# Attention scores as 64-row by 512-column products: keys of two heads side by side, zeros in each other's rows

### What is the reference?

```python
q = (x1 @ Wq).reshape(B, N, H, hd).transpose(0, 2, 1, 3)   # H = 4, hd = 32
k = (x1 @ Wk).reshape(B, N, H, hd).transpose(0, 2, 1, 3)
v = (x1 @ Wv).reshape(B, N, H, hd).transpose(0, 2, 1, 3)
scores = jnp.einsum('bhnd,bhmd->bhnm', q, k) / np.sqrt(hd).astype(np.float32)
scores = jnp.where(adjacency[None, None] > 0, scores, jnp.float32(-1000000000.0))
attn = jax.nn.softmax(scores, axis=-1)
o = jnp.einsum('bhnm,bhmd->bhnd', attn, v)
```

### What does the change do?

The keys are kept in a tile with two slots per batch: slot 0 has the rows of the even head of each pair and zeros in the rows of the odd one, slot 1 the other way round. The zeros come from a factor per partition (`in_pair`, 1 or 0) in the instruction that splits the keys, so ScalarE and VectorE each run it once per slot. A score product then takes the 64 rows of two heads by the 512 columns of both slots, and fills one bank. The first half of a query tile is the mask and high·high, the second half the other two products; the second no longer waits for the first by a semaphore. The banks of the scores swap from unit to unit, and q and k land in the pair that the first query tile of their unit does not use; so that tile's first half waits for the high parts only, its second half for the low ones. Heads now lie in their natural order. A few small tiles move in memory.

```diff
-            k_ = [sb(f"k_{n}", [P, UW], F32R, ctx) for n in ("hi", "lo")]
+            kb = [sb(f"kb_{n}", [P, UB, 2, T], F32R, blocks_ctx) for n in ("hi", "lo")]
...
+            def bank_of(par, s):
+                return 2 * ((s + par) % 2)
...
+            def q_bank(par):
+                return ps[:, bank_of(1 - par, 2), :]
+
+            def k_bank(par):
+                return ps[:, bank_of(1 - par, 2) + 1, :]
...
-                        nc.scalar.activation(k_[0][:], ps[:, 1, :], ACT.Copy).then_inc(k_hi.sem, 1)
+                        for slot in range(2):
+                            nc.scalar.activation(kb[0][:, :, slot, :], k_bank(par).rearrange("p (b c) -> p b c", b=UB),
+                                                 ACT.Copy, scale=in_pair[:, slot:slot + 1]).then_inc(k_hi.sem, 1)
...
-                        nc.vector.tensor_tensor(k_[1][:], ps[:, 1, :], k_[0][:].bitcast(F32),
-                                                ALU.subtract).then_inc(k_lo.sem, 1)
+                        for slot in range(2):
+                            last = nc.vector.scalar_tensor_tensor(
+                                kb[1][:, :, slot, :], k_bank(par).rearrange("p (b c) -> p b c", b=UB),
+                                in_pair[:, slot:slot + 1], kb[0][:, :, slot, :].bitcast(F32), ALU.mult, ALU.subtract)
+                        last.then_inc(k_lo.sem, 1)
...
+                    for h in range(HEADS):
+                        for slot in range(2):
+                            nc.vector.memset(in_pair[h * HD:(h + 1) * HD, slot:slot + 1],
+                                             float(h % 2 == slot)).then_inc(pair_made, 1)
...
-                    def score(unit, s, half):
-
-
-                        if s == 0 and half == 0:
+                    def score(unit, par, s, half):
+
+
+                        b, qt = divmod(s, 2)
+                        if half == 0:
+                            if s == 0:
+                                pe.wait_ge(q_hi.sem, q_hi.done(unit))
+                                pe.wait_ge(k_hi.sem, k_hi.done(unit))
+                            pe.wait_ge(exp_made.sem, exp_made.done(unit, s - 1 if s > 1 else 0))
+                            for bank in range(2):
+                                nc.tensor.matmul(ps[:, bank_of(par, s) + bank, :], identb[:],
+                                                 maskb[:, qt, :].unsqueeze(1).broadcast_to([P, 2, T]),
+                                                 start=True, stop=False)
+                        elif s == 0:
                             pe.wait_ge(q_lo.sem, q_lo.done(unit))
                             pe.wait_ge(k_lo.sem, k_lo.done(unit))
-                        if half == 0:
-                            pe.wait_ge(exp_made.sem, exp_made.done(unit, s - 1))
-                        else:
-                            pe.wait_ge(s_half.sem, s_half.done(unit, s + 1))
-                        b, qt = divmod(s, 2)
-                        for bank in range(2):
-                            nc.tensor.matmul(scores(s)[:, 2 * bank + half, :], identb[:], maskb[:, qt, :],
-                                             start=True, stop=False)
                         for n, (a, c) in enumerate(((0, 0), (0, 1), (1, 0))):
-                            for bank in range(2):
-                                j = 2 * bank + half
-                                rows_h = slice(head(j) * HD, (head(j) + 1) * HD)
-                                last = nc.tensor.matmul(scores(s)[:, j, :], q[a][rows_h, s * P:(s + 1) * P],
-                                                        k_[c][rows_h, b * T:(b + 1) * T], start=False, stop=n == 2)
-                        last.then_inc((s_half if half == 0 else s_mm).sem, 1)
+                            if (n > 0) == half:
+                                for bank in range(2):
+                                    pair = slice(bank * PAIR, (bank + 1) * PAIR)
+                                    last = nc.tensor.matmul(ps[:, bank_of(par, s) + bank, :],
+                                                            q[a][pair, s * P:(s + 1) * P],
+                                                            kb[c][pair, b, :, :].rearrange("p a b -> p (a b)"),
+                                                            start=False, stop=n == 2)
+                        if half == 1:
+                            last.then_inc(s_mm.sem, 1)
```

More of the change, by code:

```diff
@@ L31 @@
 I, F, G, O = range(4)
+PAIR = 2 * HD
 Y_SLOTS = 6
@@ L958, in build @@
             q = [sb(f"q_{n}", [P, UW], F32R, ctx) for n in ("hi", "lo")]
-            k_ = [sb(f"k_{n}", [P, UW], F32R, ctx) for n in ("hi", "lo")]
+            blocks_ctx = ctx.enter_context(ExitStack())
+            kb = [sb(f"kb_{n}", [P, UB, 2, T], F32R, blocks_ctx) for n in ("hi", "lo")]
+            blocks_ctx.close()
+            hid = sb("hid", [P, 2, 2, UW], F32, ctx)
+            in_pair = sb("in_pair", [P, 2], F32, ctx)
             V3 = sb("V3", [P, 2, 3, UT, HEADS, HD + 1], BF16, ctx)
@@ L992, in build @@
             q_lo = count("q_lo")
-            k_hi = count("k_hi")
+            k_hi = count("k_hi", 2)
             k_lo = count("k_lo")
+            pair_made = sem("pair_made")
             v_1 = count("v_1")
@@ L998, in build @@
             v_3 = count("v_3")
-            s_half = count("s_half", UT)
             s_mm = count("s_mm", UT)
@@ L1017, in build @@
             PS_T, PS_O, PS_G = 4, 6, 7
-            hid = sb("hid", [P, 2, 2, UW], F32, ctx)
             y3 = sb("y3", [P, Y_SLOTS, UT, D], F32, ctx)
@@ L1039, in build, with scores @@
             PAIRS = UNITS // 2
[L1041 to L1046, removed]
+            def bank_of(par, s):
+                return 2 * ((s + par) % 2)
+            def scores(par, s):
+                at = bank_of(par, s)
+                return ps[:, at:at + 2, :].rearrange("p a (b c) -> p (a b) c", b=2)
+            def q_bank(par):
+                return ps[:, bank_of(1 - par, 2), :]
+            def k_bank(par):
+                return ps[:, bank_of(1 - par, 2) + 1, :]
             with nc.Block() as block:
@@ L1212, in qkv @@
                         act.wait_ge(q_mm.sem, q_mm.done(unit))
-                        nc.scalar.activation(q[0][:], ps[:, 0, :], ACT.Copy, scale=SCALE).then_inc(q_hi.sem, 1)
+                        nc.scalar.activation(q[0][:], q_bank(par), ACT.Copy, scale=SCALE).then_inc(q_hi.sem, 1)
                         act.wait_ge(k_mm.sem, k_mm.done(unit))
-                        nc.scalar.activation(k_[0][:], ps[:, 1, :], ACT.Copy).then_inc(k_hi.sem, 1)
+                        for slot in range(2):
+                            nc.scalar.activation(kb[0][:, :, slot, :], k_bank(par).rearrange("p (b c) -> p b c", b=UB),
+                                                 ACT.Copy, scale=in_pair[:, slot:slot + 1]).then_inc(k_hi.sem, 1)
                         act.wait_ge(v_mm.sem, v_mm.done(unit))
@@ L1220, in qkv, with exps @@
                                              ACT.Copy).then_inc(v_1.sem, 1)
-                    def exps(unit, s):
+                    def exps(unit, par, s):
                         act.wait_ge(max_made.sem, max_made.done(unit, s + 1))
@@ L1225, in exps @@
                         for h in range(HEADS):
-                            last = nc.scalar.activation(prob[:, s % 2, h, :], scores(s)[:, h, :], ACT.Exp,
+                            last = nc.scalar.activation(prob[:, s % 2, h, :], scores(par, s)[:, h, :], ACT.Exp,
                                                         bias=negmax[:, s % 2, h:h + 1])
@@ L1241, in body @@
                         turn_p(unit, 0)
-                        exps(unit, 1)
+                        exps(unit, par, 1)
                         if more:
@@ L1247, in body @@
                         turn_p(unit, 1)
-                        exps(unit, 2)
+                        exps(unit, par, 2)
                         if back > 1:
@@ L1253, in body @@
                         turn_p(unit, 2)
-                        exps(unit, 3)
+                        exps(unit, par, 3)
                         if more:
@@ L1262, in body @@
                         if more:
-                            exps(unit + 1, 0)
+                            exps(unit + 1, 1 - par, 0)
+                    act.wait_ge(pair_made, 2 * HEADS)
                     make_u(0, 0)
@@ L1271, in _ @@
                     xp(1)
-                    exps(0, 0)
+                    exps(0, 0, 0)
                     walk(act, body)
@@ L1340, in qkv @@
                         dve.wait_ge(q_hi.sem, q_hi.done(unit))
-                        nc.vector.scalar_tensor_tensor(q[1][:], ps[:, 0, :], SCALE, q[0][:].bitcast(F32), ALU.mult,
+                        nc.vector.scalar_tensor_tensor(q[1][:], q_bank(par), SCALE, q[0][:].bitcast(F32), ALU.mult,
                                                        ALU.subtract).then_inc(q_lo.sem, 1)
                         dve.wait_ge(k_hi.sem, k_hi.done(unit))
```

(56 more changed lines are left out.)

### What does the profiler show before the change?

One profiled execution on the slowest core, in us unless ns is written; L12 is line 12 of the kernel. 1 busy time (PEld: TensorE's weight loads), 2 busy tenths in 40 slices (PEclk: granted clock), 3 DMA queues, 4 the chain that ended last, 5 costly groups with the idle time before them and its releaser, 6 DMA issues.

```text
span 899.8 us, 19572 instructions
## 1 busy us (share of the span) xinstructions
PE 810.6 (90%) x7059; PEld 655.8 (73%) x7059; DVE 656.6 (73%) x1527; ACT 601.8 (67%) x1236; POOL 369.2 (41%) x417
## 2 busy tenths in 40 slices
PE   5999969899999989984499999999999999997993
PEld 4999956677788867763267777788777877775662
DVE  6799849977777776658167777777777777774565
ACT  1677759867566455644277777777787777775675
POOL 5378500000002230007234555566666655553666
PEclk9999989999999999997699999999999999998997
DMA  8000000000000000010000000000000000000012
GB/s 313 2 1 1 1 1 1 0 1 1 1 0 1 1 1 0 1 49 5 0 2 2 3 2 1 0 0 0 0 0 0 0 0 0 1 2 1 25 71 94
DMA packets 5816, 13.13 MB, mean 15 GB/s; under 512 B 896, under 2 KB 2048, under 8 KB 5504
## 3 DMA queue, kind: packets, MB, share of 16 engines
q1 hardware_dynamic: 5760, 12.41, 3.7%
HBM read 8.21 MB, written 4.19 MB: 14 GB/s over the span
## 4 chain that ended last, share of the span: by engine, by line
PE 16%; POOL 13%; ACT 9%; issue 8%; DVE 5%; POOLq 1%; ACTq 0%; DVEq 0%
PE ps L1573 2%; PE ps L1491 2%; PE ps L1512 2%; ACT prob L1226 2%; POOL z L1087 2%; POOL rs L1078 2%; PE ps L1650 2%; PE ps L1546 2%; POOL X L1114 2%; POOL V L1101 2%; POOL x L1089 2%; ACT probT L1235 2%; ACT z L1207 2%; POOL V L1103 1%; PE ps L1640 1%
## 5 line engine op out<-in xcount | busy, mean ns | idle before, releaser
L688 PE MATMUL ps<-Hhi,WX 128*128 128x512 f32 (+2 forms) x460 | 153.1, 398 | 10.3 <-ACT go_l L732 5.7
L1226 ACT ACTIVATE prob<-ps,negmax 128x256 f32<-128x256 f32 x256 | 100.6, 488 | 24.1 <-DVE negmax L1356 24.1
L688 PEld LDWEIGHTS ps<-Hhi,WX 128*128 128x128 f32 x460 | 87.4, 190 | 35.3 <-ACT go_l L732 12.2
L732 ACT ACTIVATE l_room<-ps,bias 128x512 f32<-128x512 f32 (+2 forms) x98 | 65.9, 673 | 64.7 <-PE ps L688 62.6
L1364 DVE TENSOR_TENSOR probT<-ps,probT 128x512 f16<-128x512 f32 x128 | 82.4, 686 | 35.3 <-ACT probT L1235 35.3
L797 POOL TENSOR_TENSOR Hsum<-Hhi,Hlo 128x512 f32<-128x512 f32 x12 | 18.6, 1574 | 200.8 <-DVE Hlo L785 200.8
L1356 DVE TENSOR_REDUCE negmax<-ps 128x4 f32<-128x1024 f32 x64 | 78.2, 1221 | 23.3 <-PE ps L1546 22.5
L688 PE MATMUL ps<-Hlo,WX 128*128 128x512 f32 (+2 forms) x230 | 90.6, 394 | 0.0
L688 PE MATMUL ps<-hhi_l,WH 128*128 128x512 f32 (+2 forms) x256 | 75.3, 396 | 7.1 <-DVE hhi_l L783 7.1
L1573 PEld LDWEIGHTS ps<-V,probT 128*128 128x128 f16 x2560 | 70.9, 96 | 14.0 <-issue 9.0
L1573 PE MATMUL ps<-V,probT 128*128 128x33 bf16 x2560 | 76.1, 178 | 5.3 <-DVE probT L1364 4.3
(11 more groups left out here) (198 smaller groups left out, 2137.0 us busy)
## 6 DMA issues: line engine op xcount, KB each, us to landing
X<-in_x SPq DMA_DIRECT2D x8, 512.0 KB, 7.8
out<-res SPq DMA_DIRECT2D x16, 256.0 KB, 2.0
W_raw<-in_Wih SPq DMA_DIRECT2D x1, 1024.0 KB, 11.9
W_raw<-in_Whh SPq DMA_DIRECT2D x1, 1024.0 KB, 13.2
l_room<-in_rows SPq DMA_DIRECT2D x1, 576.0 KB, 3.4
adjT<-in_adjT SPq DMA_DIRECT2D x1, 256.0 KB, 2.7
adj_sb<-in_adj SPq DMA_DIRECT2D x1, 256.0 KB, 4.0
l_room<-in_W SPq DMA_DIRECT2D x2, 128.0 KB, 3.5
```

The source lines that it names most:

```text
L688: return nc.tensor.matmul(ps[:, 4 * L + g, 0:N], W[:, w, p - 1, g * P:(g + 1) * P], v, start=start, stop=stop)
L732: a = nc.scalar.activation(buf[dst[g]][:, L, 0:N], ps[:, 4 * L + g, 0:N], ACT.Tanh if g == G else ACT.Sigmoid, bias=bias[:, 4 * (p - 1) + ...
L1226: last = nc.scalar.activation(prob[:, s % 2, h, :], scores(s)[:, h, :], ACT.Exp, bias=negmax[:, s % 2, h:h + 1])
```

### How fast was the old version?

| | |
|---|---|
| median of 3 runs | 904.17 us (902.57 to 905.31) |
| the profiled execution | 901.64 us, span 899.8 us |
| TensorE matmul busy | 810.6 us (90%) |
| VectorE busy | 656.6 us (73%) |
| ScalarE busy | 601.8 us (67%) |
| GpSimd busy | 369.2 us (41%) |
| mean granted TensorE clock | 0.964 |
| score products high·high (32 x 256) | x256, 49.3 us, 381 ns of one |
| mask products (128 x 256) | x256, 49.1 us, 274 ns of one |
| row maxima | x64, 78.2 us, 1221 ns of one |
| exponentials | x256, 100.6 us, 488 ns of one |

### What was expected?

The prediction took TensorE to bound the attention stage. From 904.2 us it took 3 for the products, added 4.5 for stalls and 1.5 for the stage's start: about 907 us, 8 in 10 between 898 and 917.

### Faster or slower?

The edit cost 1.2% of the run time.

The change makes the kernel slower: 913.64 us median (913.53 to 915.88, 4 runs) against 903.37 us (902.17 to 905.31, 4 runs), a ratio of 1.0118 with a 95% interval of 1.0092 to 1.0143. The span of the profiled execution goes from 899.8 to 911.7 us.

The account below looks back on a forecast made before the run.

Parts of the forecast that it names:

- TensorE bounds the stage, and only its time and its waits count: Attention stage: TensorE is busy 113.51 us of 115 at full clock, so its time and any new waits decide.
- the products themselves save 0 to 6 us (3 us in the sum): Scores on TensorE: 64-row products run side by side, column time stays; 64 query tiles save 0 to 0.1 us each.
- the rival that ended not slower: Second score half, without mask, loads weights behind earlier work: 0.15 us off each tile, about 897 us; faster 0.22, same 0.31.
- the V remainder comes about 1 us later and stalls the window product 0.2 to 0.4 us: VectorE's remainder stands behind second key passes; TensorE stalls in each of 15 units, 3 to 6 us, 4.5 in the sum.
- The forecast's slack: Before the window product on TensorE: 0.71 us in hand between the V remainder's end at 611.57 and the product at 612.28.
- the moved banks: Score banks swapped between units: they take a wait off scores that did not stall, so no time in the sum.
- the start of the stage costs 1 to 1.5 us: Start of the attention stage: memsets and the first unit's longer chain add some 1 us, 1.5 in the sum.

### Why was the prediction right in direction, and which terms were too small?

The main cause of the measured outcome: the change makes ScalarE and VectorE pass over the keys twice, both passes stand ahead of the V remainder, and TensorE, which bounds the attention stage, waits for that remainder before its window product (`xp`). The unit became 0.58 us longer by this, over the 14 units between the first and the last convolution products. With nothing turned in the changed kernel but the order on VectorE (V remainder first), the 14 units took 324.4 us against 332.6 us in the changed kernel and 324.5 us before, and the kernel 906.94 us against 905.12 us for the kernel before timed beside it (ratio 1.0021, where the change has 1.0118). The forecast was 2.8 us more and 10.3 us were measured: the mechanism was named, and its size came out too small. The range of 898 to 917 us held the result by its width.

**That TensorE bounds the stage, and only its time and its waits count: held.** In a stretch of 115 us it was busy 113.51 us before and 110.85 us after; with the V remainder first it was 113.40 us. VectorE and ScalarE were busy 91 to 94 us both in the changed kernel and with the V remainder first, so their load does not decide the time.

**That the products themselves save 0 to 6 us (3 us in the sum): they save nothing.** The forecast said that two 64-row products would run side by side as the 32-row ones do, and that a query tile would keep its column time. The kernel with the V remainder first shows a query tile without a wait (from the transposes before it to the V products behind it):

```profile
623.85 1.07 PE L1583 MATMUL ps<-ident,prob 128*128 128x128 f32 x8
624.76 0.59 PE L1559 MATMUL ps<-maskb,identb 128*128 128x512 bf16 x2
625.28 0.50 PE L1569 MATMUL ps<-kb_hi,q_hi 64*128 64x512 f32 x2
625.71 0.66 PE L1512 MATMUL ps<-ident,o_sb 128*128 128x128 f32 x4
626.30 0.50 PE L1569 MATMUL ps<-kb_lo,q_hi 64*128 64x512 f32 x2
626.63 0.40 PE L1569 MATMUL ps<-kb_hi,q_lo 64*128 64x512 f32 x2
626.96 0.19 PE L1598 MATMUL ps<-V,probT 128*128 128x33 bf16 x1
```

The same stretch of the kernel before, with its first half from 619.63 and its second from 620.99:

```profile
618.73 1.07 PE L1557 MATMUL ps<-ident,prob 128*128 128x128 f32 x8
619.63 0.38 PE L1540 MATMUL ps<-maskb,identb 128*128 128x256 bf16 x2
...
620.49 0.65 PE L1491 MATMUL ps<-ident,o_sb 128*128 128x128 f32 x4
620.99 0.38 PE L1540 MATMUL ps<-maskb,identb 128*128 128x256 bf16 x2
621.30 0.38 PE L1546 MATMUL ps<-k_hi,q_hi 32*128 32x256 f32 x2
...
621.85 0.22 PE L1573 MATMUL ps<-V,probT 128*128 128x33 bf16 x2
```

623.85 to 626.96 is 3.11 us, 618.73 to 621.85 is 3.12 us. The pair high·high takes 0.50 us as a group and 497 ns one by one, so both do run side by side. The Trainium skill, "TensorE: Matmul & The Clock Gate", section "Why this matters for your kernels", says that products of few rows run at once when each lies in a row group of its own, and that the gain is this concurrency; by that rule the trace agrees, for 64-row products too. Zero is the lower end of the forecast's 0 to 6 us, and its middle of 3 us was too much.

**That the second half, opening without a mask, hides its weight load (the rival that ended not slower): fell.** The forecast's rival held that the second half's first weights would load behind the work ahead of them and take 0.15 us off each tile. In the rows above the four transposes at 625.71 are followed by the second half after 0.59 us; before the change (620.49) they were followed by the mask after 0.50 us, so entering the 64-row groups from there costs 0.09 us. Behind a mask it costs as much: from the mask to high·high it is 0.52 us with 512 columns in each product and 0.31 us with 256, from which the columns are estimated at 0.42 and 0.21 us, and 0.10 us is left in both.

**That the V remainder comes about 1 us later and stalls the window product 0.2 to 0.4 us: the mechanism was right, the size too small.** The remainder's delay is read from the start of `q_hi` (ScalarE's high part of the queries). Before the change:

```profile
609.01 0.64 ACT L1213 ACTIVATE q_hi<-ps 128x512 fp32r<-128x512 f32 x1
...
610.89 0.68 DVE L1348 TENSOR_TENSOR vrest<-ps,V 128x512 f32<-128x512 f32 x1
```

After it the same two start at 615.97 and at 619.13, again 0.68 us long. To the end of the remainder it was 2.56 us before (609.01 to 611.57) and 3.84 us after (615.97 to 619.81), 1.28 us more, where the forecast had about 1 us. Two terms were short. VectorE began on the low keys 1.83 us after `q_hi` started instead of 1.28 us, 0.55 us and not 0.4. The two passes held VectorE 1.33 us from the first one's start to the remainder's start, where the one pass held it 0.60 us: 0.73 us more and not 0.6. The forecast's slack was also too large: of the 0.71 us in hand, 0.14 us is what TensorE needs to start after its release. The product came 3.98 us after `q_hi`, and with the V remainder first, where it did not wait, 3.36 us: 0.62 us lost in this unit. Over 14 units it was 8.1 us, 0.58 us a unit, where 0.2 to 0.4 us a unit and 3 to 6 us were forecast. Part of the size is the form of the passes. With a factor per partition one ScalarE pass takes 746 ns against 653 ns with a constant. The Trainium skill, "ScalarE: Activation LUTs", section "What ACT_TABLE_LOAD costs", says that each operand of one value per partition adds about 93 ns to an activation; by that rule the trace agrees (93 ns). On VectorE a low-key pass takes 746 ns, a plain subtraction 682 ns. The forecast gave the moved banks nothing, since the scores had not stalled. But with the second key passes alone, added to the kernel before with its old banks, the first scores did come 0.21 us late, for the low keys, and the window product another 0.21 us, for the V remainder; in the changed kernel the first scores came in time (the mask 2.41 us after `q_hi`, as before).

**That the start of the stage costs 1 to 1.5 us: more in the profiled executions.** The memsets did cost 1.0 us: ScalarE's first activation starts 3.53 us after `std`, its last instruction ahead of the stage, instead of 2.51 us. Before and then after:

```profile
426.71 1.65 ACT L1178 ACTIVATE u<-X,nmr,rstd 128x128 f32<-128x128 f32 x4 [2.25 <-DVEq L89]
```

```profile
427.75 1.65 ACT L1188 ACTIVATE u<-X,nmr,rstd 128x128 f32<-128x128 f32 x4 [3.27 <-DVE in_pair L1434]
```

But from `std` (424.20 and 424.22 us) to the first of the 15 convolution groups it is 30.5 us before and 34.1 us after, 3.6 us more. Over 1 us of it is the same stall in the first unit, where the window product waited 1.06 us for the V remainder. Over 1 us more is TensorE's clock in the stage's first products: the first window products took 3.44 us before and 3.75 us after, and the first eight convolution products 1.16 us before and 2.08 us after, when the clock stood at its lower level of 1.2 GHz. The windows of 432 to 436 us show it, before and then after:

```profile
432.00:436.00 4.00, 1.16 (x8) 0.97 (x8) 2.00 (x10) 2.12 (x5) 0.00 (x0) 0.86 0.00 0
```

```profile
432.00:436.00 4.00, 3.25 (x11) 2.21 (x10) 0.00 (x0) 2.13 (x5) 0.00 (x0) 0.50 0.00 0
```

TensorE had done nothing for 9.52 us ahead of these first products before the change and for 10.54 us after it. The timed executions say that the late start matters. The kernel before has executions at two mean granted clocks: in one set of 30, 16 were at 0.956 to 0.959 and took 904.81 to 907.74 us, 14 at 0.963 to 0.965 and took 900.25 to 903.38 us; the profiled one is of the second kind (0.964). With ScalarE's wait for the memsets ahead of its first work, in the changed kernel and in two variants of it, none of 24 executions was above 0.961. With the V remainder first and that wait moved to just ahead of the first split of the keys, 6 of 10 were at 0.963 to 0.965 again, and the median was 904.32 us against 906.94 us without the move. The late start is not all that decides it: the profiled execution with the wait moved had the early start and the products at 1.2 GHz, and adding only the second key passes to the kernel before left 2 of 9 executions at 0.962, the rest at 0.954 to 0.960. How the one leads to the other stays open. By this, part of the 10.3 us is the clock and not the stall: against the 16 executions at the lower clock (median 906.33 us) the changed kernel is 7.3 us slower, though it was not timed beside them.

**The sum.** 904.2 - 3 + 4.5 + 1.5 gave 907; with the terms as measured in the two profiled executions it is 899.8 + 0 + 8.1 + 3.6 = 911.5 us of span, and the profile has 911.7. So all three terms were too low: nothing saved instead of 3 us, 8.1 us and another 1.06 us in the first unit for the stall instead of 4.5, and 2.5 us instead of 1.5 for the rest of the start. That the spans add up so well is partly luck, as both executions reach `std` at 424.2 us, and those of the other kernels, whose part ahead of it is the same, between 422.8 and 426.7 us. The timed medians are 10.3 us apart.

### What carries over to other kernels?

Joining small products into wider ones gained nothing on TensorE here (3.11 against 3.12 us for a query tile), as the columns that pass, and the number of times the array changes its row groups, stayed the same; count those two and not the instructions. Before adding a pass on an engine with time to spare, look at what stands behind it in that engine's order and who is released by it: here an engine idle for a fifth of the time stalled the one that bounds the stage, because 0.7 us of slack met 1.3 us of delay. And the cure can be only an order, release first what is wanted first: it took the 14 units from 332.6 to 324.4 us.

### What did the runs show of the hardware?

- Two 64-row by 512-column products in different row groups and banks run side by side as two 32-row ones do: 0.50 us for the pair, 497 ns for one.
- Weights for 64-row products wait for the full-row products ahead of them: between two mask products of 512 columns and high·high, the weight loads sat 0.42 us, against 0.21 us with masks of 256 columns. In both forms the load is on record at the start of its product and not ahead of it.
- A factor per partition made the ScalarE copy of 128x512 93 ns longer (653 to 746 ns).
- TensorE's clock in the first products of a stage differed between executions: eight convolution products took 1.16 us at the full level in two of the six profiled kernels (the one before and the one with only the second key passes added to it), and 2.08 us at the lower one in the other four. With only the second key passes added, the 22 us from the first of the 15 convolution groups on also ran at 0.84 granted: it lost 7.0 us over 14 units, 5.3 us of them over the last 13.
